# Repeating the rows of negated maxima by a DMA on ScalarE's queue instead of by three VectorE casts

**Profile.** The page is one execution under the profiler, slowest core; times in us unless marked ns, Lnnn a source line. Parts: engine busy times, 40 slices in busy tenths (PEclk is TensorE's granted clock), DMA queues, the critical chain, the costliest instruction groups (busy, mean ns, idle before and its releaser), DMA issues. The chain is left out here.

```text
span 1659.1 us, 19662 instructions
## 1 busy us (share of the span) xinstructions
PE 1241.0 (75%) x6824; PEld 796.4 (48%) x6824; DVE 1012.1 (61%) x2425; ACT 634.1 (38%) x1058; POOL 438.9 (26%) x336
## 2 busy tenths in 40 slices
PE   4678947999738769776748797589986595696766
PEld 3347733444426356554333575344435453575633
DVE  3648986776456445456454599767755564544663
ACT  2444422665414422132516344236562253221333
POOL 0225520444321410002130454104451233000021
PEclk9679967999867778776858699679997577795867
DMA  5220019331027000001020200554300630000020
GB/s 178 49 77 1 1 47 270 77 77 39 0 77 210 6 15 1 1 11 43 6 53 25 77 1 1 152 165 115 77 1 5 197 92 0 15 1 4 8 48 13
DMA packets 58734, 92.72 MB, mean 56 GB/s; under 512 B 16522, under 2 KB 21914, under 8 KB 57994
## 3 DMA queue, kind: packets, MB, share of 16 engines
q1 hardware_dynamic: 58634, 91.44, 19.7%
HBM read 56.99 MB, written 28.13 MB: 51 GB/s over the span
## 5 line engine op out<-in xcount | busy, mean ns | idle before, releaser
L615 DVE TENSOR_REDUCE s_score_max<-banks 128x1 f32<-128x512 f32 x256 | 166.1, 686 | 56.8 <-PE banks L600 56.2
L285 POOL TENSOR_TENSOR rstd<-var_eps,consts 128x4 f32<-128x4 f32 (+1 forms) x60 | 58.6, 986 | 480.8 <-DVE var_eps L267 480.8
L677 ACT ACTIVATE s_weights<-banks 128x512 f32<-128x512 f32 x256 | 140.1, 594 | 99.7 <-PE banks L667 98.7
L309 PE MATMUL banks<-consts,x_norm 128*128 128x128 f32 x176 | 44.7, 411 | 157.8 <-DVE x_norm L292 154.7
L693 POOL TENSOR_TENSOR s_masked<-s_weights,consts 128x512 f32<-128x512 f32 x64 | 81.9, 1280 | 236.2 <-ACT s_weights L677 236.2
L600 PE MATMUL banks<-s_k_stack,q_stack 96*128 96x512 f32 x256 | 116.6, 467 | 9.3 <-DVE s_score_max L615 6.4
L1193 POOL TENSOR_TENSOR e_gate_sigmoid<-e_gate_sigmoid,e_gate_clipped 128x512 f32<-128x512 f32 x64 | 95.1, 1488 | 76.5 <-ACT e_gate_sigmoid L1181 76.5
L667 PE MATMUL banks<-q_stack,s_k_stack 104*128 104x512 f32 x256 | 114.3, 458 | 0.2
L309 PEld LDWEIGHTS banks<-consts,x_norm 128*128 128x128 f32 x176 | 29.4, 205 | 175.6 <-DVE x_norm L292 169.4
L330 PE MATMUL banks<-normT_hi,w_hi 128*128 128x512 f32 x164 | 83.4, 509 | 19.7 <-DVE normT_lo L321 10.9
L315 ACT ACTIVATE normT_hi<-banks 128x512 fp32r<-128x512 f32 x44 | 26.0, 595 | 159.0 <-PE banks L309 159.0
(11 more groups left out here) (357 smaller groups left out, 3065.1 us busy)
## 6 DMA issues: line engine op xcount, KB each, us to landing
q_stack<-qk_scratch SPq DMA_DIRECT2D x84, 256.0 KB, 4.4
qk_scratch<-s_weights SPq DMA_DIRECT2D x64, 256.0 KB, 3.2
s_k_stack<-qk_scratch SPq DMA_DIRECT2D x48, 256.0 KB, 6.4
qk_scratch<-w_proj_parts SPq DMA_DIRECT2D x32, 256.0 KB, 6.0
e_w_raw<-in_w SPq DMA_DIRECT2D x8, 512.0 KB, 4.6
q_stack<-L0x_proj_parts SPq DMA_DIRECT2D x48, 64.0 KB, 2.0
w_q_stack<-qk_scratch SPq DMA_DIRECT2D x12, 256.0 KB, 4.6
q_stack<-L3x_proj_parts SPq DMA_DIRECT2D x48, 64.0 KB, 2.0
```

What stands on the lines that cost most here:

```text
L309: mm = pe.transpose(bank[:, t * P:(t + 1) * P], self.core.n[:, NT * u + t, :], self.core.K("ident"))
L615: ins = v.tensor_reduce(self.t.mx[:, n % 2, t, lane:lane + 1], bank, AX, ALU.max)
L677: a.activation(self.t.p[0:self.keys, i % 3, lane, :], bank[0:self.keys, :], ACT.Exp, scale=self.scale)\
```

**Old kernel.**

| | before |
|---|---|
| median of three runs | 1658.18 us |
| all runs | 1659.45, 1656.16, 1658.18 us |
| span of the profiled execution | 1659.1 us |
| TensorE matmul busy | 1241.0 us (75%) |
| VectorE busy | 1012.1 us (61%) |
| ScalarE busy | 634.1 us (38%) |
| GpSimd busy | 438.9 us (26%) |
| casts into lanes 1 to 3 (96 of them) | 38.7 + 9.9 us |

**Reference program.**

```python
def _mha(x, y, wq, wk, wv, ...):
    xn = _ln(x, lnx_g, lnx_b)
    yn = _ln(y, lny_g, lny_b)
    q = jnp.einsum('bsc,hcd->bhsd', xn, wq)
    k = jnp.einsum('btc,hcd->bhtd', yn, wk)
    v = jnp.einsum('btc,hcd->bhtd', yn, wv)
    a = jax.nn.softmax(jnp.einsum('bhsd,bhtd->bhst', q, k) * D ** (-0.5), axis=-1)
    if causal:
        s, t = (a.shape[-2], a.shape[-1])
        mask = (jnp.arange(t)[None, :] > jnp.arange(s)[:, None]).astype(a.dtype)
        a = a * mask
    o = jnp.einsum('bhst,bhtd->bhsd', a, v)
    ...
```

**Change tried.** The three casts and the function that makes them are removed. ScalarE, having copied the rows into lane 0, waits for its own copy and issues one DMA that reads lane 0 three times and writes lanes 1 to 3 (8 partitions, 3 x 512 elements of 4 bytes, 48 KB). TensorE waits for the DMA's semaphore, which a DMA raises by 16, in place of the casts'.

```diff
     def scalar_max(self, a, n):
         if n <= 7:
             bank = self.b.N.read(a, (self.name, "nm", n)).bitcast(BF16)
-            a.activation(self.q(n)[STK:STKM, 0, :], bank[STK:STKM, 0:T], ACT.Copy).then_inc(self.b.N.free, 1)
-
-    def vector_max_rows(self, v, n):
-        if n <= 7 and not self.narrow:
-            self.b.N.done(v, (self.name, "nm", n))
             rows = self.q(n)[STK:STKM]
-            for lane in range(1, 4):
-                ins = v.tensor_copy(rows[:, lane, :], f32(rows[:, 0, :]))
-            ins.then_inc(self.s_mr, 1)
-
+            a.activation(rows[:, 0, :], bank[STK:STKM, 0:T], ACT.Copy).then_inc(self.b.N.free, 1)
+            if not self.narrow:
+                self.b.N.done(a, (self.name, "nm", n))
+                a.dma_start(f32(rows[:, 1:4, :]), f32(rows[:, 0, :]).unsqueeze(1).to_broadcast([STKM - STK, 3, T]))\
+                    .then_inc(self.s_mr, 16)
 
     def tensor_exps(self, pe, i, lane):
         n, kt = divmod(i, self.nkt)
...
             else:
-                pe.wait_ge(self.s_mr, n + 1)
+                pe.wait_ge(self.s_mr, 16 * (n + 1))
...
         self.vector_negate(v, ch, 0)
         second(v)
-        self.vector_max_rows(v, 0)
...
                 for piece in first:
                     self.vector_max(v, piece)
-                self.vector_max_rows(v, self.turns(i))
                 for piece in second:
                     self.vector_max(v, piece)
...
-                if kt == 3:
-                    self.vector_max_rows(v, n + 1)
                 for piece in second:
                     self.vector_max(v, piece)
```

**Predicted.** TensorE and the engines feeding it were taken to run as a loop with the casts at its tightest joint. Terms of -3.5 (self), -11.5 (wide) and +5.5 us (early wide) summed to -9.5 us: 1649 us, range 1637 to 1662.

**Effect.** The kernel now needs 0.78% more time.

The changed kernel took 1672.89 us (median of 6 runs, 1664.45 to 1676.41) against 1657.10 us (1654.38 to 1659.45): a ratio of 1.0078, interval 1.0051 to 1.0106. It is slower, where 1649 us was forecast.

What follows compares the result with a forecast made beforehand.

Steps and rivals of the forecast that it cites:

- The copy releases TensorE 2.2 us after ScalarE's copy: Self step: DMA landing about 2.0 us after issue, plus an estimated 0.2 us, releases TensorE at about 340.75.
- 0.1 us too late in my sum: Self step: the DMA releases TensorE at about 340.75, 0.1 us later than the casts did.
- Each self step gains 0.25 us, 3.5 us in all: Self blocks: VectorE starts the following maxima 1.1 us earlier; -0.25 us for each of 14 steps, -3.5 us in all.
- The later wide steps gain 1.3 us each, 11.5 us in all: Wide block: without the casts the division ends some 1.3 us sooner; about nine steps over both passes give -11.5 us.
- the rows land no later than the casts' end: Wide block: the DMA's rows land at about 528.8, no later than the casts' end at 529.05.
- Four early wide steps lose 0.7 us each: First four steps of each wide block, during query-stack loads: copy may take 3 us or more; +0.7 us each, +5.5 us.
- The strongest way to the other side: All 32 steps: copies take 3 us or more, stalling TensorE 0.7 us extra; +22 us, 1670 us; slower by over 0.2%: 0.20.

**Why the prediction was wrong.**

The main cause: TensorE waits for the DMA. It repeats the rows later than three casts did, and the first product of every step needs them. A kernel that issues a DMA of the same shape at the same places (into device memory instead of the stack, with the old rows left in lanes 1 to 3), which TensorE doesn't wait for, took 1650.3 us (1638.7 to 1662.0); the changed kernel, which waits, took 1670.2 us (1662.5 to 1681.8) on the same chip in the same rounds. The wait for the arrival is thus worth 19.9 us, and in the trace of the changed kernel TensorE's products stand still for 28.2 us for these copies. The kernel without any repetition took 1655.2 us where the one with casts took 1658.5, and the one with the unawaited DMA 1650.3 where the one with casts took 1658.1. So the change removed a cost of 3 to 8 us and put one of some 17 to 20 in its place (ratios of 1.0071 with the wait against 0.9966 and 0.9950 without it); the net was 12 to 16 us.

**The copy releases TensorE 2.2 us after ScalarE's copy (wrong, the step that failed).** I took the 2.0 us in which 64 KB transfers between on-chip tiles land, and added 0.2 for ScalarE's wait and the semaphore, which no row gave. Measured are 2.84 us from the end of ScalarE's copy to the product in most self steps, and up to 2.96. Of this 0.03 passes before the issue, and 2.81 from the issue on, of which ScalarE's queue is busy with the issue for 0.70; how the rest divides between the transfer and TensorE's release no row shows. The casts had met the need: the product then began 2.09 us after ScalarE's copy, and in the kernel without casts or DMA it begins no earlier, since TensorE's own work fills that time. So the slack was 2.1 us, and 0.1 us too late in my sum was 0.75 us too late on the chip. The Trainium skill, "SBUF — State Buffer", section "The DMA setup-cost knee", puts a roughly fixed 2 us on every DMA however small; the 2.81 us from issue to use here lie above that figure.

**Each self step gains 0.25 us, 3.5 us in all (wrong in sign).** Steps took 17.15 us instead of 16.84, and the two self blocks grew by 2.1 and 2.4 us. I had added a delay on TensorE and a relief of VectorE as if both counted, and the 0.25 us came from no row. With neither casts nor DMA a step took 16.41 us. The casts added 0.43 us to that, and the DMA adds its whole delay: 16.41 + 0.75 = 17.16. With the DMA in place, three casts of the same size put back on VectorE made the step 17.18 us, only 0.03 us more. So the relief of 0.43 us a step is there to be had only when TensorE has nothing to wait for.

**The later wide steps gain 1.3 us each, 11.5 us in all, because VectorE's casts stand ahead of the division (right in the steps at full clock, and not in the block).** ScalarE's wait for the division did fall from 2.78 to 1.28 us, and steps at or near full clock took 7.85 us with the casts, 6.11 us with neither casts nor DMA, and 6.10 to 6.61 us with the DMA. But steps at half clock took 9.18 us without the casts, with TensorE busy throughout, and there VectorE's relief can give nothing. So at a mean granted clock of 0.70 the block took 78.0 us without any repetition and 78.0 to 78.2 us with the casts. With the DMA it took 81.7 us at 0.71, and with DMA and casts 81.8 and 82.1 us at 0.69. The sum had no term for the clock. It also let the rows land no later than the casts' end; in the step that I had read they released TensorE 2.84 us after ScalarE's copy, where the casts had taken 2.57.

**Four early wide steps lose 0.7 us each, and the later ones nothing (mis-sized).** The block's first product began 5.8 us after ScalarE's copy (5.6 in the second block) where it had begun 2.6 (3.4) us after it before: this one step lost 2.2 to 3.2 us. TensorE stood still there for 3.85 us, and the copy took 5.80 us from its issue to the product, with eight 256 KB stores of SyncE issued around it. Later copies stalled it too: by 2.37 us after a copy beside three 256 KB loads, and by 1.42 us after one that took the 2.81 us of the self steps. The Trainium skill, "DMA: Bandwidth & Descriptors", section "Issuing engines are not separate DMA queues", says that DMAs of all issuing engines run on the same 16 DMA engines and interleave; the first copy's 5.80 us against 2.81 us in self agree with it, though no run left the stores out.

**The strongest way to the other side (right in the main, and given too small a chance, 0.20 for a slower kernel at all).** It said that every copy would take 3 us or more, from ScalarE's issue and from queues shared with the loads, that all 32 steps would stall TensorE by 0.7 us more than counted, with VectorE's freed time idle, and 1670 us; 1672.9 and 1670.2 us were measured. In `self` this is what happened, with 2.84 us for the 3. But 25 of the 32 copies stalled TensorE and not all, the freed time was not idle in the wide steps at full clock, and issuing without waiting cost nothing. That the number fits so well is in part luck.

What stays open: with the DMA in self alone the kernel took 1667.3 us and with it in wide alone 1671.1 us, which together is more than the whole loss. The wide block's length moved between 74.3 and 86.3 us as its granted clock went from 0.80 to 0.66, and no run held the clock fixed; so how the loss divides between the two blocks is known only roughly. An estimate at like clocks, from 81.7 us (0.71) against 78.1 us (0.70), is 3.6 us for each wide block and, with the 2.1 to 2.4 us of each self block, some 12 us in all.

**What to carry to other kernels.**

Before a small engine copy is turned into a DMA, measure how long its consumer can wait after the copy's source is ready, and set that against the time from a DMA's issue to its consumer, issue included: here 2.1 us of slack against 2.8 us, and 5.8 us beside eight 256 KB stores. Time freed on an engine and time added to the same consumer's wait must not be summed; whichever ends last counts. And ask at which clock the freed engine was the limit: here VectorE's relief shortened wide steps at full clock by 1.7 us (7.85 to 6.11), and at half clock TensorE was busy for the whole step. The Trainium skill, "DMA: Bandwidth & Descriptors", section "Rules for kernel authors", advises to issue a DMA early and wait late so that its fixed cost overlaps with work: the DMA that nobody waited for in time cost nothing here, and the one awaited at once cost 20 us.

**What the runs showed of the hardware that was not expected.**

- One 48 KB DMA kept ScalarE's queue for 0.70 us, where SyncE's 256 KB loads of the same stack took 0.45 us each (median of 84). It hardly delayed the exponents: in the step shown, at 341.04 + 0.70 = 341.74 the queue was free, and the next exponent began at 341.78, 0.61 us after its product at 341.17; before the change such a gap was 0.54 us.
- Each copy made 1024 / 32 = 32 packets on its queue, though it has only 8 x 3 = 24 rows of 2 KB. The Trainium skill, "DMA: Bandwidth & Descriptors", section "Why a DMA increments its semaphore by 16 and not by 1", says that the number of engines is the largest up to 16 that divides the slowest dimension of both sides, and that each adds a semaphore write; for 8 partitions that is 8 engines, and 24 + 8 = 32 agrees.
- TensorE's granted clock moves between two levels, 1.2 and 2.4 GHz, and the changed kernel's wide block took 74.3 us at a mean of 0.80 of full speed and 81.7 us at 0.71. That is a swing of 7.4 us for the same instructions, as large as half of the change's effect, and TensorE's waits for the copies don't make it: they were 8.6 us in the short block and 7.3 us in the long one.
